# Start-up order and weight loads of a two-layer attention and expert kernel

## The diff under test

Six edits. ScalarE does its first small copy, and so loads its table, ahead of the key pairs. The tensor for idle matmuls shrinks to one column that is read by broadcast. GpSimd scales the rows of batch 0 ahead of the key weights. TensorE starts with 7 idle matmuls of 512 columns, turns the context, does 2 more, all four first scores, then 3 more; before it did 1 of 256 columns and 10 of 512, the turn, three scores, 4 more, and the fourth score. SyncE loads qof without waiting for w1, and kvw and what follows it only when both value sums of batch 0 are done (`pv0`). GpSimd loads w2 at that same event, behind `values(1)`.

```diff
@@ -77,7 +77,7 @@
         w3 = sb("w3", [128, C, E, HID], bf16)
         w2 = sb("w2", [128, E, D], bf16)
         minus_half = sb("minus_half", [128, 1])
-        idle = sb("idle", [128, 512], bf16)
+        idle = sb("idle", [128, 1], bf16)
         warm = sb("warm", [128, 1], bf16)
 
 
@@ -284,8 +284,8 @@
             sp.wait_ge(ctx_loaded[1], 16)
             sp.dma_start(small[:, :, :], io["small"]).then_inc(small_in, 16)
             sp.dma_start(ebias[:, :], io["e_b"].to_broadcast([128, E])).then_inc(small_in, 16)
-            sp.wait_ge(w1_cast, 16)
             sp.dma_start(qof[:, :, :, :], io["qof"]).then_inc(qof_in, 16)
+            sp.wait_ge(pv0, nth(pv0, 0))
             sp.dma_start(kvw[:, :, :], io["kvw"]).then_inc(kv_in, 16)
             load_rows(K_B, Q_B, kv_rows_in)
             sp.dma_start(sw2[:, :], io["sw2"]).then_inc(small_in, 16)
@@ -368,7 +368,10 @@
 
             def load_cast(w, name, done):
 
-                pool.wait_ge(ctx_loaded[1], 16)
+                if name == "w2":
+                    pool.wait_ge(pv0, nth(pv0, 0))
+                else:
+                    pool.wait_ge(ctx_loaded[1], 16)
                 pool.dma_start(w[:, :, :, :] if name != "w2" else w[:, :, :], io[name]).then_inc(done, 16)
 
             def last_weights():
@@ -381,14 +384,14 @@
             identity()
             exponent()
             zeros()
+            rsqrt('P', 0)
             key_weights()
-            rsqrt('P', 0)
             load_cast(w1, 'w1', w1_cast)
             values(0)
             rsqrt('P', 1)
             load_cast(w3, 'w3', w3_cast)
+            values(1)
             load_cast(w2, 'w2', w2_cast)
-            values(1)
             rsqrt('M', 0)
             rsqrt('M', 1)
             rms_k(0)
@@ -414,7 +417,7 @@
 
             def early_copy():
                 act.wait_ge(idle_zeroed, 1)
-                copy(warm[:, :], idle[:, 0:1]).then_inc(warmed, 1)
+                copy(warm[:, :], idle[:, :]).then_inc(warmed, 1)
 
             def pair_keys(b, p):
 
@@ -489,6 +492,7 @@
                                      second_banks[b][r][:, :], ACT.Exp).then_inc(exp1, 1)
 
             load_consts()
+            early_copy()
             pair_keys(0, 0)
             pair_keys(0, 1)
             pair_keys(1, 0)
@@ -548,7 +552,6 @@
             turned(qT, qT_out, qT_kept, 0, D)
             keep_hidden(1, 0)
             keep_hidden(1, 1)
-            early_copy()
             turned(x2T, x2T_out, x2T_kept, 1)
             turned(q_scaledT, q_scaledT_out, q_scaledT_kept, 0)
             max1_rows(0, 0)
@@ -874,7 +877,8 @@
 
                 pe.wait_ge(idle_zeroed, 1)
                 for _ in range(times):
-                    mm(out[:, 0:columns], idle[:, 0:128], idle[:, 0:columns], start=True, stop=True)
+                    mm(out[:, 0:columns], idle[:, :].to_broadcast([128, 128]), idle[:, :].to_broadcast([128, columns]),
+                       start=True, stop=True)
 
             def turn_context(b):
                 pe.wait_ge(ident_made, 2)
@@ -1168,14 +1172,14 @@
                 pe.wait_ge(fw_made, 1)
                 linear(gen[b][:, 0:D], x3T[b], fw).then_inc(f_out, 1)
 
-            keep_busy(1, sc[3], 256)
-            keep_busy(10, sc[3])
+            keep_busy(7, up[1])
             turn_context(0)
+            keep_busy(2, up[1])
             score_pair(0, 0, 0)
             score_pair(0, 0, 1)
             score_pair(0, 0, 2)
-            keep_busy(4, sc[3])
             score_pair(0, 0, 3)
+            keep_busy(3, up[1])
             score_pair(0, 1, 0)
             score_pair(0, 1, 1)
             score_pair(0, 1, 2)
```

## The program it belongs to

```python
# x, ctx_2048: (16, 128, 256) float32
x = x + L0_xattn(layernorm(x), ctx, ctx)   # 8 heads of 16 rows; softmax(q k / 4) v
x = x + moe(layernorm(x), ...)             # 8 experts, the best 2 of each token, and a shared one
x = x + L1_xattn(layernorm(x), ctx, ...)   # 16 heads of 16, rms-normed q and k of the first 257 rows, ...
x = x + (layernorm(x) @ (weight * scale_weight[:, None]).T + bias)
return x
# L0_xattn: qk = einsum('bdm,bdn->bmn', qh, kh) * scale; sm = softmax(qk); ret = einsum('bmn,bcn->bcm', sm, vh)
# moe: h = silu(xb @ w1e.T) * (xb @ w3e.T); out += h @ w2e.T for each expert e of the token
# L1_xattn: q = rms_norm(x @ q_w + q_b); k, v from the context with k_img_w, v_img_w; out @ o_w + o_b
```

## Baseline

| | |
|---|---|
| median of 3 runs | 76.08 us (75.61 to 81.61) |
| profiled execution | 75.81 us, its span 74.0 us (slowest core; others from 72.1) |
| busy share of the span | TensorE 87%, VectorE 69%, ScalarE 47%, GpSimd 23% |
| weight loads, issue to landing | w (each of three) 8.7 us, qof 10.4, kvw 11.3 |
| first product with kvw starts | 34.22 us |
| DMA | 5.02 MB, mean 68 GB/s; up to 287 GB/s in one slice |

### One profiled run, no edit

How to read it: one execution, slowest core, us unless ns; L and a number is a source line. 1 busy time by engine, 2 the same in 40 slices (tenths; PEclk the granted TensorE clock), 3 DMA queues, 4 the chain that set the end, 5 groups by cost and what they waited for, 6 DMA issues and landing times. The chain is left out here.

```text
span 74.0 us, 1983 instructions; the slowest of 8 cores (72.1 to 74.0 us)
## 1 busy us (share of the span) xinstructions
PE 64.1 (87%) x753; PEld 41.4 (56%) x755; DVE 51.2 (69%) x148; ACT 34.9 (47%) x96; POOL 17.4 (23%) x47
## 2 busy tenths in 40 slices
PE   3999949999967975999998999799989999899450
PEld 1333236466536753954745777476669778677130
DVE  4654998837744352588999999958971799487720
ACT  0097034738321959239049489951377407620200
POOL 6154850000000021000058433125230000061420
PEclk9999999999999999999999999999999999999999
DMA  0921769999997850000000000000000000000022
GB/s 2 226 72 32 137 107 202 153 175 171 256 287 283 251 162 11 9 4 0 4 0 0 0 0 0 0 9 0 0 0 4 9 0 0 0 9 0 0 71 71
DMA packets 2457, 5.02 MB, mean 68 GB/s; under 512 B 528, under 2 KB 1424, under 8 KB 2448
## 3 DMA queue, kind: packets, MB, share of 16 engines
q1 hardware_dynamic: 1872, 3.29, 14.5%
q0 software_dynamic: 432, 1.57, 13.4%
q10 hardware_dynamic: 144, 0.04, 0.4%
HBM read 6.21 MB, written 0.26 MB: 87 GB/s over the span
## 5 line engine op out<-in xcount | busy, mean ns | idle before, releaser
L877 PE MATMUL sc<-idle 128*128 128x512 bf16 (+1 forms) x15 | 5.7, 551 | 1.3 <-DVE idle L588 1.3
L641 DVE TENSOR_REDUCE nmax<-sc 128x2 f32<-128x512 f32 x8 | 5.1, 685 | 2.3 <-PE sc L944 2.1
L454 ACT ACTIVATE probs<-sc 128x512 f32<-128x512 f32 x9 | 4.7, 605 | 4.2 <-PE sc L970 4.2
L308 POOL TENSOR_SCALAR veM<-mvM 128x1 f32<-128x1 f32 x2 | 0.4, 188 | 25.5 <-DVE mvM L580 25.5
L961 PE MATMUL sc<-xnP,k_pair 32*128 32x128 f32 x72 | 4.2, 284 | 1.1 <-issue 1.1
L733 DVE TENSOR_REDUCE nmax<-sc 128x4 f32<-128x512 f32 x6 | 3.8, 685 | 1.9 <-PE sc L1100 1.9
L944 PE MATMUL sc<-k_pair,xnP 32*128 32x512 f32 x16 | 4.9, 626 | 0.0
L961 PEld LDWEIGHTS sc<-xnP,k_pair 32*128 32x128 f32 x72 | 3.5, 186 | 2.1 <-issue 1.8
L990 PE MATMUL gen<-probs,val 128*32 128x128 f32 x128 | 4.3, 275 | 0.0
L877 PEld LDWEIGHTS sc<-idle 128*128 128x128 bf16 x15 | 1.8, 131 | 4.5 <-issue 3.0
L990 PEld LDWEIGHTS gen<-probs,val 128*32 128x32 f32 x128 | 3.3, 109 | 1.1 <-issue 1.0
(11 more groups left out here) (186 smaller groups left out, 167.2 us busy)
## 6 DMA issues: line engine op xcount, KB each, us to landing
w<-in_w POOLq DMA_DIRECT2D x3, 512.0 KB, 8.7
qof<-in_qof SPq DMA_DIRECT2D x1, 768.0 KB, 10.4
xc<-in_xc SPq DMA_DIRECT2D x4, 128.0 KB, 3.4
kvw<-in_kvw SPq DMA_DIRECT2D x1, 512.0 KB, 11.3
rows<-in_rows SPq DMA_DIRECT2D x1, 512.0 KB, 5.4
small<-in_small SPq DMA_DIRECT2D x1, 264.0 KB, 2.6
rows<-in_rows SPq DMA_DIRECT2D x1, 256.0 KB, 11.2
out_y<-probs SPq DMA_DIRECT2D x2, 128.0 KB, 1.7
```

The lines of the kernel that those rows point to most:

```text
L454: nc.scalar.activation(probs0[b][:, PAIR * g:PAIR * g + PAIR, :, j * 128:(j + 1) * 128], again_banks[b][j][g][:, :].rearrange("n (p i m) - ...
L641: V.tensor_reduce(nmax0[b][:, j, PAIR * g:PAIR * g + PAIR], score_banks[b][j][g][:, :].rearrange("m (p n) -> m p n", p=PAIR), AX.X, ALU.ma ...
L877: mm(out[:, 0:columns], idle[:, 0:128], idle[:, 0:columns], start=True, stop=True)
```

## On the chip

Slower: a run takes 5.5% more time than it did.

| | before | after |
|---|---|---|
| median | 76.1 us (75.61 to 81.61) | 80.11 us (79.41 to 81.07) |
| profiled execution | 75.81 us, span 74.0 | 80.45 us, span 78.6 |
| spans of the eight cores | 72.1 to 74.0 | 74.2 to 78.6 |
| mean granted TensorE clock of a core | 0.988 to 1.000 | 0.953 to 0.978 |

The changed kernel is slower: ratio 1.055, 95% interval 1.041 to 1.069, some 4.2 us, where 74.9 us had been predicted. Ratios here compare undisturbed executions, while medians are over all, so the two can point apart for a kernel whose executions fall into two groups.

A forecast was written before the change was run, and what follows sets the result against it. The prediction held that a chain of waits, not a full engine, sets the order in the first twelve microseconds. From 75.8 us it took 0.45 for the start and 0.5 for the stall: 74.9 us, range 73.9 to 76.2.

The forecast's parts named there:

- the delayed key and value weights would likely cost nothing: Key and value weights, first used at 34.22: some 14 us of room against 11.3 of landing, so likely no cost.
- the start brings 0.3 to 0.7 us: First twelve microseconds: table loaded ahead, rows earlier, scores from 5.4 to 5.8 instead of 6.10, all passing to the exponentials.
- the fourth score beside the first three gives nothing: First scores on TensorE: the fourth is needed only after three maxima, so moving it gives nothing by itself.
- the stop of 1.1 us in a loop without waits has an even chance to shrink: TensorE's 1.10 us standstill before 22.67, taken for a late instruction fetch behind transfers: 0.5 us gain expected.
- The way to slower that was named: At the first scores: TensorE still at its lower clock, scores twice 1.13, later maxima, a stall elsewhere: 76.6 us.

## Looking back

### Why the prediction was wrong

**The main cause.** The kernel went from 76.1 to 80.1 us because the change moved the shared expert's second weight, sw2, without naming it. Its load stands behind the key and value weights in SyncE's queue, which now waits for the value sums of batch 0; it was issued at 20.96 us in place of 15.49 and landed 11.4 us later. The product that scores the experts (the gate, `gate(0)`) doesn't use sw2 but waits for it, since three loads count on one semaphore and the gate waits for the full count of 48. TensorE stood still for 0.90 to 3.64 us depending on the core, and its clock fell. With sw2 on a semaphore of its own and no transfer moved, the ratio to the kernel before fell from 1.055 to 0.998 in four of 11 executions, and the median of all 11 was 77.6 us; what the other seven kept is told below. With the new loads alone, on the old start, the ratio was 1.055 too; with the new start alone 0.989.

**The failed step: that the delayed key and value weights would likely cost nothing.** The prediction weighed 14 us of room against 11.3 us of landing for kvw alone, and this holds: on no core did TensorE wait for kvw. But a wait put in a queue's stream delays all that stands behind it, here also two loads of rows and sw2. The rows' users come after 36 us; the gate comes at 28.9. Neither the queue behind the new wait nor the counts behind `small_in` entered the sum, so a wait of up to 3.64 us, and the lower clock behind it, stood there at nothing.

**The size: a stop of 3.6 us cost 6.** On the slowest core the stretch from the gate product to the first product with kvw went from 4.01 to 6.33 us, at a granted clock of 0.55 from 30 to 35 us, that is, mostly at the lower of the two levels, 1.2 GHz; the value products took 1.94 us for 1.08. Over the cores the stretch is 5.56 to 6.86 us. With the wait filled by 14 idle matmuls the gate was still about 3 us late, the granted clock stayed at 1.00 and the stretch went back to 4.01 on all cores; the kernel took 78.3 us in place of 80.1. So idleness, not the transfers in flight, took the clock. The Trainium skill, on the page "TensorE: Matmul & The Clock Gate", Part 1, says that the throttled state is the default and activity releases it. The run with the wait filled agrees (1.00 against 0.55).

**That the start brings 0.3 to 0.7 us: right in kind, and somewhat more.** The table load went to 1.23 us, ahead of the constants, and the first turn of the row maxima moved from 10.66 to 9.85 us in the median of the cores, and to 10.10 with the new start alone. The start alone was worth a ratio of 0.989, 0.85 us. One reading in it was off: the prediction held that the fourth score beside the first three gives nothing. The scores did start at 5.46, as forecast, but four together took 1.74 us for 1.13, so that the first maxima were little earlier (7.17 for 7.26); part of the gain is that the fourth bank is ready when the third maximum is done (four maxima in 2.48 us for 2.72).

**That the stop of 1.1 us in a loop without waits has an even chance to shrink: it did.** The stretch from the second batch's turn of maxima to its first exponential, which holds that loop, took 3.79 us before in the median of the cores, 4.16 with the new start alone, 3.33 with the new loads alone and 3.34 with both. So the loads' move gave 0.45 us, where 0.5 had been forecast. The mechanism, a late fetch of instructions behind transfers, fits the traces: on the core with the stop of 1.10 a 16 KB instruction packet began at 19.7 us, took 1.8 us, and TensorE went on at 22.67, while the DMA engines moved 256 to 287 GB/s from 18.5 to 22.2 us; in the changed kernel they moved 10 to 55 GB/s from 17.7 to 21.6, and the core profiled there didn't stop.

A stop came back at 29 us. In the profiled execution of the kernel with the gate freed of sw2, three of eight cores stopped for 0.4 to 1.6 us at the fourth value product of batch 1, amid the moved transfers. With w2 loaded early again, ten of 11 executions took 74.9 to 76.3 us, where without that seven of 11 took 76.9 to 78.7; one core still stopped for 1.24. On each of the cores that stop there, an instruction packet began 2.2 to 2.5 us before TensorE went on, and where none stops that packet came earlier. That these stops are late fetches is thus well supported, but no run moved the fetch alone, and why it is late on some cores only stays open.

**The way to slower that was named, TensorE still at its lower clock at the first scores: not what happened** in the changed kernel's profile. Its granted clock is 1.00 from 5 to 30 us, and falls only behind the wait.

### What to carry to other kernels

A wait added ahead of one transfer is added ahead of every later transfer of that queue: list them all, and for each the first wait on its semaphore, not the first instruction that reads its data. A semaphore shared by several loads makes each consumer wait for the last of them; give a load that is moved its own. And a stop of TensorE in mid-kernel is to be priced at its length plus the slow stretch that can follow: here 3.6 us grew to 6. Length alone doesn't tell whether it follows. A wait of 0.90 us in the changed kernel was followed by a stretch of 5.69 us at a granted clock of 0.74, and one of 1.02 us, with the new loads alone, by 4.09 us at 1.00.

The page "DMA: Bandwidth & Descriptors" of the Trainium skill, in its section "Why a DMA increments its semaphore by 16 and not by 1", tells that a wait for the earlier load's count can pass on a later load's first increments. By that rule the counts can't simply be lowered while the loads share the semaphore, and the kernel with the gate freed gave sw2 another one for this reason. No run here tried the other way.

### What the runs showed of the hardware that was not expected

One core can lose far more than a wait, by chance. In one execution of 84.22 us, of the kernel with the gate freed of sw2 and w2 loaded early, a single core took 82.5 us, the others 71.7 to 74.1. Its context landed late, so TensorE idled 0.68 us ahead of the turn and 0.88 ahead of the scores:

```profile
0.99 3.07 PE L878 MATMUL up<-idle 128*128 128x512 bf16 x7 [0.99 <-DVE idle L589]
4.74 0.41 PE L866 MATMUL gen<-ident_f,xc 128*128 128x128 f32 x2 [0.68 <-DMA xc<-in_xc]
4.99 0.60 PE L878 MATMUL up<-idle 128*128 128x512 bf16 x2
6.46 2.03 PE L946 MATMUL sc<-k_pair,xnP 32*128 32x512 f32 x8 [0.88 <-DVE xnP L585]
```

```profile
5.00:10.00 5.00, 4.12 (x18) 1.23 (x18) 3.29 (x9) 1.70 (x5) 4.18 (x10) 0.72 0.59 92
10.00:15.00 5.00, 4.45 (x41) 2.44 (x45) 2.81 (x7) 0.64 (x2) 0.40 (x1) 0.50 1.02 214
15.00:20.00 5.00, 5.00 (x39) 2.79 (x39) 2.24 (x5) 2.33 (x5) 0.00 (x0) 0.50 1.06 181
20.00:25.00 5.00, 5.00 (x68) 3.09 (x64) 1.47 (x3) 1.58 (x3) 0.00 (x0) 0.50 0.28 48
```

The columns are the window, its length, busy time of TensorE, its weight load, VectorE, ScalarE and GpSimd, then the granted clock, the DMA share and GB/s. From 10 us the clock stayed at 0.50, the lower level, until 30 us, though TensorE was busy 4.45 to 5.00 of every 5 us. Here the way to slower that the prediction named did come: a granted clock of 0.72 from 5 to 10 us, and scores of 2.03 us. Two short gaps stand ahead of it, but what kept the clock down through 20 busy microseconds is open, and only one profile shows it. The new start is not needed for such a loss: with the new loads on the old start one execution took 83.41 us, two of its cores 81.6 and 81.2 at a mean granted clock of 0.868, and one of the kernel before took 81.61; neither left a trace that would tell whether it was the same.

The second surprise is the size of the stops with no releaser: up to 1.57 us, at the same matmul of a stream, on some cores of a launch and not on others.
